# Moving a position table and a weight rounding into a recurrence, and placing a bias tile by DMA

## The chip, the cores and the metric

The program runs on all 8 cores of one Trainium2 chip. Each core has TensorE (PE: matmuls and transposes), VectorE (DVE), ScalarE (ACT), GpSimd (POOL) and SyncE (SP, which here only issues DMAs), 16 DMA engines, an on-chip memory of 128 partitions (SBUF) and eight banks in which TensorE leaves its results (PSUM). Every core works on its own batch element of 512 tokens by 128 features; the cores exchange nothing. The time of a run is that of the slowest core, in device microseconds (us).

## The reference

The network has four layers; each computes `x = x + s * g`, where `s` is an attention branch and `g = silu(...)` a gate branch. Two layers matter here.

```
# layer 0 gate: a recurrence over the 8 batch elements, width 512 x 128
f, i = sigmoid(x_t @ wf + c @ uf + bf), sigmoid(x_t @ wi + c @ ui + bi)
c    = f * c + i * tanh(x_t @ wc + c @ uc + bc)          # 8 steps; then one product with uo and wo

# layer 1 attention: a bias that depends on i - j only
pos  = arange(-n+1, n)[:, None]
h    = silu(layernorm(pos @ w0 + b0, ln0_g, ln0_b))
h    = silu(layernorm(h @ w1 + b1, ln1_g, ln1_b)) @ w2 + b2   # the position table, 16 heads
bias = h[i - j + (n-1)]                                       # 16 x 512 x 512, causal

# layer 1 gate: weights are rounded to -1, 0, 1
scale = max(mean(abs(w)), 1e-8);  w_t = clip(round(w / scale), -1, 1)
g     = gelu(x @ w1_t.T + b1) @ w2_t.T + b2
```

None of the position table, the bias tile and the rounded weights depends on the tokens.

## The kernel before, in words

The program is a row of stages. A stage is one block with code for each engine, written out in order; semaphores order the engines within it, and a barrier of all five engines ends it (`st.end()`). So an engine, SP with its queue of DMAs included, can hold up the whole next stage. The stages that matter here, in order of time:

1. **The recurrent gate** (`recurrent_gate`, from L500). Eight steps of one ring. TensorE multiplies the state `cT` by three 128x128 matrices (L541), having already added the inputs' share for that step into the same banks (`from_input`, L533). ScalarE applies sigmoid, sigmoid, tanh from PSUM (L569). VectorE forms `keep = f * cT` (L608), `i * g` (L610) and the new state (L611). Then come a product with `uo`, one with `wo`, a sum (L618), a tanh (L575) and a silu (L577). SP issues the weights of the next attention and small loads.
2. **The first attention** (`attention_stage`, L664 on), all 16 heads, four query blocks; SP has nothing to do in it.
3. **norm n1** (`norm_stage`): gate times attention, layer norm, transposes. Its ScalarE code waits first for two small loads (a gain and a shift).
4. **The position table** (`position_table`, L979 to L1112): 640 positions in 5 tiles of 128. Layer norm on VectorE and ScalarE, transposes (L1099), a product with `w1` (L1104), again layer norm and transposes, a product with `w2` (L1108, L1110), then the negated table `minus` of 16 partitions (a head each) by 640 values, which is written to DRAM (L1002). Between the two layers VectorE rounds the gate's two weight matrices (L1024 to L1033).
5. **The ternary gate** (`ternary_gate`): products with the rounded weights (L1231, L1240), gelu, silu. SP meanwhile reads the 16 heads' tiles back from DRAM: partition p of `bias_rows` gets the table shifted by p (L1213).
6. **Placing the bias** (`place_bias`): the tiles' rows lie in reverse order, so TensorE multiplies each by a reversal matrix (L1153), ScalarE and VectorE copy the results out in turn (L1165, L1182), POOL masks the diagonal block of each (L1141). VectorE and TensorE also prepare the null key's part (L1174 to L1190, L1157).
7. **The second attention** (`attention_stage` again), causal, which reads `bias`.

Nothing plans or reorders; the order on each engine is that of the code. PSUM bank numbers are left out of names in the profile (`ps`).

Of the kernel before, what the change touches and what calls it, by code (L numbers as in the profile page):

```python
# [16 lines left out]
P = 128  # L17
# [15 lines left out]
NPOS = 640  # L33

# [90 lines left out]
class RecurrenceWork:  # L125


    def __init__(self, nc, ctx, c, w):
# [3 lines left out]
        self.x = sb("x", [P, CORES, QB, D])  # L132
# [14 lines left out]
class PositionWork:  # L147


    def __init__(self, nc, ctx, c, w):  # L150
# [3 lines left out]
        names = ["w0", "b0", "ln0_g", "ln0_b", "b1", "ln1_g", "ln1_b"]  # L154
        self.row = {n: sb(n, [P, D]) for n in names}
        self.w1, self.w2, self.b2 = sb("w1", [P, D]), sb("w2", [P, H]), sb("b2", [H, 1])
        self.minus = sb("minus", [H, NPOS])
        pairs = [(self.row[n][:], row_bcast(w["L1_attn_pb_" + n], D)) for n in names]
        pairs += [(self.w1[:], w["L1_attn_pb_w1"]), (self.w2[:], w["L1_attn_pb_w2"]),
# [258 lines left out]
def norm_all(nc, c, k):  # L418

    with ExitStack() as ctx:  # L420
# [7 lines left out]
        with nc.Block() as block:  # L428
            @block.sync
            def _(sp):  # L430
                c.early.issue(sp, "recurrence")
# [65 lines left out]
def recurrent_gate(nc, c, work, ahead=()):  # L497
# [4 lines left out]
    with ExitStack() as ctx:  # L502
# [3 lines left out]
            "tanhed", "came_ahead", "zeroed", "placed", "picked")  # L506
        wt, bias, bo_row, c_first = work.wt, work.bias, work.bo_row, work.c_first
# [7 lines left out]
        with nc.Block() as block:  # L515
            @block.sync
            def _(sp):
                for dst, src in ahead:
                    sp.dma_start(dst, src).then_inc(came_ahead, 16)
                c.early.issue(sp, "position", "ternary", "router", "delta")  # L520
                if ahead:
                    sp.wait_ge(came_ahead, 16 * len(ahead))

            @block.tensor
            def _(pe):
                pe.wait_ge(loaded, 16 * n_loads)

# [9 lines left out]
                for t in range(CORES):  # L537
# [5 lines left out]
                    if t + 1 < CORES:  # L543
                        from_input(t + 1)

                pe.wait_ge(cready, CORES + 1)
                for q in range(QB):
                    last = nc.tensor.matmul(c.ps[6][:, q * P:(q + 1) * P], cT[:, CORES % 2, q * P:(q + 1) * P],
                                            wt["uo"][:], start=True, stop=True)
                last.then_inc(cu_ready, 1)  # L550
                for b in range(NB):
# [7 lines left out]
                    last.then_inc(h_ready, 1)  # L559

            @block.scalar
            def _(act):
                act.wait_ge(loaded, 16 * n_loads)
                for t in range(CORES):
                    for k, n in enumerate("fic"):
                        act.wait_ge(cpart, 3 * t + k + 1)
                        if t >= 2 and k == 0:
# [3 lines left out]
                                             bias=bias["b" + n][:]).then_inc(gated, 1)  # L571
                for b in range(NB):
                    act.wait_ge(h_added, b + 1)
                    g = c.g[:, b * QB:(b + 1) * QB, :]
                    nc.scalar.activation(g, g, ACT.Tanh).then_inc(tanhed, 1)  # L575
                act.wait_ge(tanhed, NB)
# [3 lines left out]
            def _(pool):  # L580
                k = c.narrow
                nc.gpsimd.memset(k.tops[:], 0.0).then_inc(zeroed, 1)
# [10 lines left out]
            def _(dve):  # L593
                parts = c.ident[:].rearrange("p (h l) -> p h l", l=PACK)[:, :, 0:2]
                belongs = c.narrow.belongs
                nc.vector.tensor_reduce(belongs[:], parts, AX, ALU.add).then_inc(picked, 1)
                dve.wait_ge(picked, 1)
                nc.vector.tensor_copy(c.narrow.pick[:],
                                      belongs[:].unsqueeze(2).broadcast_to([P, HEADS_PER_JOB, P])).then_inc(picked, 1)
                chain = Chain(dve, dve_done)  # L600
                dve.wait_ge(loaded, 16 * n_loads)
                chain.link(nc.vector.memset(keep[:], 0.0))
                nc.vector.tensor_scalar(cT[:, 0, :], keep[:], c_first[:], None, ALU.add).then_inc(cready, 1)
                for t in range(CORES):
# [6 lines left out]
                    nc.vector.tensor_tensor(cT[:, (t + 1) % 2, :], keep[:], i, ALU.add).then_inc(cready, 1)  # L611
                dve.wait_ge(cu_ready, 1)
                nc.vector.tensor_tensor(cu[:], c.ps[6][:].rearrange("p (q d) -> p q d", d=D),
                                        over_blocks(bo_row[:], QB), ALU.add).then_inc(cu_added, 1)
                dve.wait_ge(cu_added, 1)
                for b in range(NB):
# [3 lines left out]
                                            ALU.add).then_inc(h_added, 1)  # L620
        st.end()
# [42 lines left out]
def attention_stage(nc, c, a, b, w):  # L664
# [5 lines left out]
    with ExitStack() as ctx:  # L670
# [37 lines left out]
        with nc.Block(no_gpsimd_drain=True) as block:  # L708
            @block.gpsimd
# [1998 lines left out]
```

## Time and profile before

| what | us |
|---|---|
| time, median of 3 runs | 992.38 (991.03 to 994.07) |
| the profiled execution's own time | 1001.6 |
| its span on the slowest core (core 7) | 999.4 |
| spans of the other cores | 983.7 to 999.3 |
| TensorE / VectorE / ScalarE / POOL busy in that span | 692.6 / 633.8 / 344.0 / 151.7 |

The profiled execution is about 9 us longer than the median of the runs shown; differences between two profiles are to be set against the profile's own time, and then carried over to the median. In a row of the windows view, each engine's busy time in a stretch stands with its number of instructions, then the granted TensorE clock (1.00 is 2.4 GHz, 0.50 is 1.2 GHz), the mean busy share of the 16 DMA engines and the GB/s they moved. In a timeline row the brackets hold how long the engine had been idle and what released it. SPq rows are DMA issues.

### The profile page before, as it was taken

The page shows a single profiled execution, that of the slowest core. Times are in us where ns is not written, and L with a number is a line of the kernel's source. Part 1 is how long each engine was busy: PE and PEld are TensorE (multiplying, and loading weights), DVE is VectorE, ACT ScalarE, POOL GpSimd, SP SyncE. Part 2 cuts the span into 40 slices and gives each one's busy share as a digit, 9 for nine tenths or more (in the row PEclk, how much of TensorE's full clock was granted, in tenths as well). Part 3 has the DMA queues.
Part 4 walks back from the last instruction along what each step waited for, and adds up shares of the span by engine and source line. Part 5 has one row for each costly group of instructions (what it writes and reads, how often), then busy time and mean ns, then how long its engine had stood idle before and what let it go on. Part 6 is the DMA issues. An engine that isn't in the chain of part 4 may idle for free. (4 is left out here: it accounts for less than half of the span.)

```text
span 999.4 us, 13765 instructions; the slowest of 8 cores (983.7 to 999.4 us)
## 1 busy us (share of the span) xinstructions
PE 692.6 (69%) x3994; PEld 405.0 (41%) x3994; DVE 633.8 (63%) x3110; ACT 344.0 (34%) x795; POOL 151.7 (15%) x231
## 2 busy tenths in 40 slices
PE   1697999993388999824745355547304799995996
PEld 0343366662244566611213123224202456663564
DVE  4643465655624667343799999999994456741543
ACT  2233465553333555322311222022202335663321
POOL 0200044340011333110410221021101300000000
PEclk9998999996588588855865677758657768996899
DMA  4230000001170000023000000000002150000000
GB/s 118 73 66 1 1 1 2 2 2 27 26 168 1 1 2 1 2 86 89 0 1 1 0 1 1 1 1 1 1 0 65 40 160 1 2 2 1 1 1 11
DMA packets 32091, 23.94 MB, mean 24 GB/s; under 512 B 6368, under 2 KB 27776, under 8 KB 32016
## 3 DMA queue, kind: packets, MB, share of 16 engines
q1 hardware_dynamic: 32016, 23.05, 9.2%
q8 instruction: 33, 0.54, 0.2%
q14 instruction: 42, 0.34, 0.1%
HBM read 22.74 MB, written 0.30 MB: 23 GB/s over the span
## 5 line engine op out<-in xcount | busy, mean ns | idle before, releaser
L1637 DVE SCALAR_TENSOR_TENSOR l_steps<-d_gram,l_steps 128x30 f32<-128x30 f32 (+3 forms) x510 | 128.7, 252 | 0.2 <-issue 0.2
L1680 PE MATMUL ps<-d_outer,d_minus_beta 128*128 128x512 f32 (+1 forms) x64 | 54.7, 978 | 105.2 <-ACT d_gram L1719 65.3
L717 POOL TENSOR_SCALAR a_probs<-a_probs,a_rinv 128x512 f32<-128x512 f32 (+3 forms) x128 | 76.6, 612 | 154.2 <-DVE a_rinv L903 154.2
L1630 DVE TENSOR_TENSOR_SCAN l_steps<-d_gram,l_steps 128x2 f32<-128x2 f32 x511 | 85.7, 168 | 1.8
L1719 ACT ACTIVATE d_gram<-ps 128x512 f32<-128x512 f32 (+1 forms) x32 | 18.9, 591 | 177.5 <-DVE l_steps L1637 169.6
L1616 DVE TENSOR_SCALAR l_steps<-l_steps 128x1 f32<-128x1 f32 x512 | 74.4, 145 | 3.0 <-ACT d_gram L1719 2.9
L759 PE MATMUL ps<-a_KT,a_QT 64*128 64x512 f32 (+3 forms) x256 | 72.1, 624 | 2.4 <-ACT a_probs L830 1.0
L1680 PEld LDWEIGHTS ps<-d_outer,d_minus_beta 128*128 128x128 f32 x64 | 15.6, 285 | 139.7 <-issue 88.4
L1581 DVE TENSOR_TENSOR_SCAN l_states<-d_one,l_states,d_change 128x16 f32<-128x16 f32 x248 | 70.5, 284 | 0.3
L770 PE MATMUL ps<-ident,a_probs 128*128 128x128 f32 x416 | 64.9, 298 | 2.2 <-POOL a_probs L717 1.0
L770 PEld LDWEIGHTS ps<-ident,a_probs 128*128 128x128 f32 x416 | 47.6, 148 | 44.0 <-POOL a_probs L717 38.4
L890 DVE TENSOR_REDUCE a_top<-ps 128x1 f32<-128x512 f32 x64 | 41.4, 687 | 36.9 <-PE ps L759 36.9
L783 PE MATMUL ps<-a_PT,a_V 128*64 128x128 f32 x832 | 64.6, 297 | 0.0
L830 ACT ACTIVATE a_probs<-ps,a_top 128x512 f32<-128x512 f32 x64 | 43.4, 683 | 41.1 <-DVE a_top L890 41.1
L2406 ACT ACTIVATE a_PT<-ps 128x512 f32<-128x512 f32 (+1 forms) x96 | 45.4, 528 | 34.7 <-PE ps L2250 22.6
L783 PEld LDWEIGHTS ps<-a_PT,a_V 128*64 128x64 f32 x832 | 47.5, 145 | 12.6 <-issue 12.5
L885 DVE CUSTOM_DVE_ANT_0 a_biased<-ps,bias,a_null_s 128x128 f32<-128x128 f32 (+3 forms) x64 | 32.7, 548 | 27.0 <-PE ps L759 27.0
L830 ACT ACTIVATE a_probs<-a_biased,a_top 128x128 f32<-128x128 f32 (+3 forms) x64 | 35.4, 554 | 41.0 <-DVE a_top L885 40.8
L1659 POOL TENSOR_TENSOR d_outer<-l_key 128x512 f32<-128x512 f32 (+1 forms) x32 | 32.9, 1038 | 60.6 <-PE ps L1680 37.0
L1705 PEld LDWEIGHTS ps<-l_w,d_hT 128*128 128x128 f32 x256 | 38.8, 239 | 8.2 <-issue 5.6
L918 DVE COPY a_PT<-ps 128x512 f32<-128x512 f32 (+3 forms) x64 | 37.1, 580 | 7.7 <-PE ps L770 7.7
L1705 PE MATMUL ps<-l_w,d_hT 128*128 128x128 f32 x256 | 38.1, 320 | 2.2 <-ACT d_hT L1732 2.2
(403 smaller groups left out, 1387.5 us busy)
## 6 DMA issues: line engine op xcount, KB each, us to landing
bias_rows<-table SPq DMA_DIRECT2D x16, 256.0 KB, 9.9
l_w<-in_L_ffn_W_dram SPq DMA_DIRECT2D x16, 256.0 KB, 5.0
g_x<-in_all_latents_dram SPq DMA_DIRECT2D x8, 256.0 KB, 4.7
l_wg<-in_L_ffn_wg_dram SPq DMA_DIRECT2D x8, 192.0 KB, 5.2
l_wu<-in_L_ffn_wu_dram SPq DMA_DIRECT2D x8, 192.0 KB, 5.0
l_wd<-in_L_ffn_wd_dram SPq DMA_DIRECT2D x8, 192.0 KB, 5.2
a_wq<-in_L_attn_Wq_dram SPq DMA_DIRECT2D x2, 512.0 KB, 3.6
a_wo<-in_L_attn_Wo_dram SPq DMA_DIRECT2D x2, 512.0 KB, 7.3
```

What stands on the lines that cost most here:

```text
L717: nc.gpsimd.tensor_scalar(probs[:, n % PROBS, 0:width], probs[:, n % PROBS, 0:width], rinv[:, n:n + 1], 1.0, ALU.mult, ALU.mult).then_inc( ...
L759: nc.tensor.matmul(c.ps[n % S_BANKS][:, 0:a.keys(m) * P], queries, keys, start=True, stop=True).then_inc(scored, 1)
L770: last = nc.tensor.transpose(c.ps[T_BANK + side][:, k * P:(k + 1) * P], probs[:, n % PROBS, k * P:(k + 1) * P], c.ident[:])
L783: last = nc.tensor.matmul(c.ps[O_BANK + group % 2][DH * side:DH * (side + 1), (m % GROUP) * P:(m % GROUP + 1) * P], a.values(w, m, side, k ...
L830: nc.scalar.activation(probs[:, n % PROBS, 0:width], src, ACT.Exp, bias=top[:, n:n + 1], scale=-1.0 if a.bias is not None else 1.0, accum_ ...
L1581: pieces.append(lambda d=d, start=start: nc.vector.tensor_tensor_scan(k.states[:, j, d, :], one[:], change[:, d, :], start, ALU.mult, ALU. ...
L1616: chain.mark(nc.vector.tensor_scalar(share, k.r[:, t:t + 1], -CLAMP, CLAMP, ALU.max, ALU.min))
L1630: chain.mark(nc.vector.tensor_tensor_scan(pair(S + t + 1, S), row[:, s:s + 2], pair(t, 2 * S + 1), 0.0, ALU.mult, ALU.add))
L1637: last = nc.vector.scalar_tensor_tensor(out=k.r[:, rest], in0=row[:, s + 2:n], scalar=share, in1=k.r[:, rest], op0=ALU.mult, op1=ALU.add)
L1680: nc.tensor.matmul(c.ps[gram_banks[j % 2]][:, 0:CHUNK * width(j)], minus_beta[:], outer[:, j % 2, :, 0:width(j)], start=True, stop=True).t ...
L1705: last = nc.tensor.matmul(c.ps[4 + d % 2][:, q * P:(q + 1) * P], hT[:, d % 2, f, q * P:(q + 1) * P], k.w2[:, d, f, :], start=f == 0, stop= ...
L2406: nc.scalar.activation(PT[:, late % 2, hl, part_at[part]:part_at[part] + widths[part]], c.ps[exp_banks[n % 3]][:, 0:widths[part]], ACT.Exp ...
```

## The change

- In the recurrent gate's stage, the code of the position table and of the rounding is spread over the eight steps: the first layer norm before step 0, then after the state of a step is made, a piece per step on VectorE; on TensorE five transposes after the inputs of step 1, a two-column product after those of step 2, five products with `w1` after those of step 3, five transposes after those of step 7, and the product with `w2` at the end. ScalarE applies the norm's gain and shift from PSUM (they become columns) with an identity and a sigmoid, and VectorE multiplies the two (`silu_of`).
- The loads of the position and ternary weights are issued one stage earlier, those of the second attention's weights in norm n1.
- The table in DRAM becomes (16, 128, 640): in the first attention, SP writes each head's 640 values 128 times (4 DMAs of 4 heads), waits, and reads the bias tile back with a row step of 639 values (16 DMAs), so that each row comes out in its place and no reversal is needed.
- The stages `position_table` and `place_bias` are gone. POOL's 16 masks and the null key's preparation go into the ternary gate's stage.
- `bias` takes the place in SBUF of the recurrence's input tiles.

```diff
@@ class PositionWork
-        names = ["w0", "b0", "ln0_g", "ln0_b", "b1", "ln1_g", "ln1_b"]
+        names, columns = ["w0", "b0", "b1"], ["ln0_g", "ln0_b", "ln1_g", "ln1_b"]
@@ norm_all
-                c.early.issue(sp, "recurrence")
+                c.early.issue(sp, "recurrence", "position", "ternary")
@@ recurrent_gate, sync and tensor
-                c.early.issue(sp, "position", "ternary", "router", "delta")
+                c.early.issue(sp, "router", "delta")
...
                     if t + 1 < CORES:
                         from_input(t + 1)
+                    if t == 0:
+                        turn_hidden(0)
+                    if t == 1:
+                        pe.wait_ge(pos_opened, 1)
+                        pe.wait_ge(summed, 2)
+                        nc.tensor.matmul(c.ps[7][:, 0:2], c.ones[:], row_sum[:], start=True, stop=True).then_inc(spread, 1)
+                    if t == 2:
+                        pe.wait_ge(scale_read, 1)
+                        second_hidden()
+                    if t == 6:
+                        turn_hidden(1)
...
+                pe.wait_ge(pos_silued, 2)
+                for bank, part, n in parts:
+                    last = nc.tensor.matmul(c.ps[6 + bank][0:H, 0:n], position.w2[:], hidT[:, part], start=True,
+                                            stop=True)
+                last.then_inc(pos_made, 1)
@@ recurrent_gate, scalar
+                    if t == 0:
+                        open_hidden(0)
+                    if t == 4:
+                        root_of(1)
+                open_hidden(1)
                 for b in range(NB):
                     act.wait_ge(h_added, b + 1)
                     g = c.g[:, b * QB:(b + 1) * QB, :]
                     nc.scalar.activation(g, g, ACT.Tanh).then_inc(tanhed, 1)
+                act.wait_ge(pos_made, 2)
+                for bank, part, n in parts:
+                    nc.scalar.activation(position.minus[:, part], c.ps[6 + bank][0:H, 0:n], ACT.Identity,
+                                         bias=minus_b2[:], scale=-1.0).then_inc(table, 1)
@@ recurrent_gate, vector, after the state of step t
+                    if t == 0:
+                        dve.wait_ge(ternary.loaded, 16 * ternary.n_loads)
+                        for i, m in enumerate(mats):
+                            nc.vector.tensor_reduce(row_sum[:, i:i + 1], m, AX, ALU.add,
+                                                    apply_absolute_value=True).then_inc(summed, 1)
+                    if t == 1:
+                        silu_of(0)
+                    if t == 2:
+                        dve.wait_ge(spread, 1)
...
+                        round_to_ternary(0)
+                    if t == 3:
+                        dve.wait_ge(pos_made, 1)
...
+                        statistics()
+                    if t == 4:
+                        round_to_ternary(1)
+                    if t == 5:
+                        normalise(1)
...
+                silu_of(1)
@@ attention_stage (minus is given for the first attention only)
+            if minus is not None:
+                @block.sync
+                def _(sp):
+                    for h in range(0, H, HEADS_PER_WRITE):
+                        sp.dma_start(c.table[h:h + HEADS_PER_WRITE],
+                                     minus[h:h + HEADS_PER_WRITE, :].unsqueeze(1).broadcast_to([HEADS_PER_WRITE, P, NPOS])
+                                     ).then_inc(c.table_written, 16)
+                    sp.wait_ge(c.table_written, 16 * H // HEADS_PER_WRITE)
+                    for h in range(H):
+                        sp.dma_start(c.bias[:, h, :], bass.AP(tensor=c.table.tensor,
+                                                              offset=c.table.offset + h * P * NPOS + P - 1,
+                                                              ap=[[NPOS - 1, P], [1, S]])).then_inc(c.bias_placed, 16)
@@ ternary_gate
+                pool.wait_ge(c.bias_placed, 16 * H)
+                for h in range(H):
+                    diag = c.bias[:, h, S - P:S]
+                    nc.gpsimd.affine_select(out=diag, in_=diag, compare_op=ALU.is_ge, fill=MASKED, base=0,
+                                            pattern=[[-1, P]], channel_multiplier=1).then_inc(masked, 1)
...
+                    if b > 0:
+                        pe.wait_ge(gelued, 1)
+                        pe.wait_ge(k.loaded, 16 * k.n_loads)
+                        pe.wait_ge(picked, 2)
+                        for t in range(H * DH // P):
+                            last = nc.tensor.matmul(c.ps[0][0:H, 0:D], k.null_pick[:, t, :], k.wo[:, t, :],
+                                                    start=t == 0, stop=t == H * DH // P - 1)
+                        last.then_inc(null_made, 1)
@@ layer1
-        position_table(nc, c, position, ternary, ahead=weights)
-        rows = table_rows(c, ctx.enter_context(nc.sbuf_tensor("bias_rows", [P, H, S], F32)))
-        ternary_gate(nc, c, ternary, rows)
-        a.bias = ctx.enter_context(nc.sbuf_tensor("bias", [P, H, S], F32))
-        place_bias(nc, c, rows, a.bias, k)
+        k.loaded, k.n_loads = c.early.add("attention", weights), len(weights)
+        norm_stage(nc, c, "n1", True, second=(w["L1_attn_ln_g"], w["L1_attn_ln_b"]), early=("attention",))
+        ternary_gate(nc, c, ternary, k)
+        a.bias = c.bias
```

On TensorE, in the gate's ring, this is what stands in a row before, from the inputs of step 3 to the state's products of step 4 (`allT` the inputs, `g_cT` the state):

```order
L541 MATMUL ps<-g_cT,g_uc 128x512
L533 MATMUL ps<-allT,g_wf 128x512
L533 MATMUL ps<-allT,g_wi 128x512
L533 MATMUL ps<-allT,g_wc 128x512
L541 MATMUL ps<-g_cT,g_uf 128x512
L541 MATMUL ps<-g_cT,g_ui 128x512
```

and this stands there now (`bias` is the place of the inputs, `pb_w` is `w1`, `g_hidT` the turned hidden layer):

```order
L579 MATMUL ps<-g_cT,g_uc 128x512
L571 MATMUL ps<-bias,g_wf 128x512
L571 MATMUL ps<-bias,g_wi 128x512
L571 MATMUL ps<-bias,g_wc 128x512
L562 MATMUL ps<-pb_w,g_hidT 128x128 x5
L579 MATMUL ps<-g_cT,g_uf 128x512
L579 MATMUL ps<-g_cT,g_ui 128x512
```

Five products have moved in ahead of the state's products of step 3; ahead of those of steps 1 and 7 stand five transposes each, ahead of those of step 2 one product of two columns.

On SP, from the gate's last load past the first attention to the loads of norm n1, before:

```order
L77 DMA l_in_bv<-in_L_attn_bv_dram 128x1
L515 UNCONDITIONAL_BRANCH
L278 UNCONDITIONAL_BRANCH
L281 DMA n_a_gain<-in_L_attn_ln_g_dram 128x1
L281 DMA n_a_shift<-in_L_attn_ln_b_dram 128x1
```

and now, with the first attention's piece (L868 to L876) between:

```order
L537 UNCONDITIONAL_BRANCH
L868 UNCONDITIONAL_BRANCH
L871 DMA table<-pb_minus 512x1x640 x4
L876 DMA bias<-table 128x512 x16
L866 UNCONDITIONAL_BRANCH
L281 UNCONDITIONAL_BRANCH
L284 DMA n_a_gain<-in_L_attn_ln_g_dram 128x1
L284 DMA n_a_shift<-in_L_attn_ln_b_dram 128x1
L78 DMA a_wq<-in_L_attn_Wq_dram 128x1024
```

Twenty DMAs now stand ahead of norm n1's two loads, and the sixteen of them that read wait for the four that write.

## Rows read from the trace of the kernel before

**Rows 1.** Spans and granted clock of the cores.
```profile
core 3: 990.9 us, clock 0.812
...
core 7: 999.4 us, clock 0.796
```

**Rows 2.** Windows of core 7: stages 1, 2, 4, 5 and 6.
```profile
42.40:95.30 52.90, 45.71 (x112) 20.70 (x112) 20.27 (x30) 20.09 (x28) 5.32 (x13) 0.99 0.31 65
95.30:233.10 137.80, 133.00 (x1008) 82.90 (x1008) 76.08 (x148) 71.35 (x177) 44.02 (x65) 0.98 0.01 1
...
244.90:274.40 29.50, 8.03 (x26) 5.01 (x27) 19.68 (x63) 8.93 (x14) 0.14 (x1) 0.50 0.18 44
274.40:286.80 12.40, 9.55 (x40) 5.85 (x40) 0.69 (x1) 5.83 (x7) 0.00 (x0) 0.83 0.89 179
286.80:308.20 21.40, 17.59 (x48) 8.06 (x48) 8.35 (x15) 5.04 (x9) 5.97 (x18) 0.92 0.36 93
```

**Rows 3.** The same view, most of the second attention: core 0, then core 7.
```profile
309.00:426.00 117.00, 97.95 (x717) 62.43 (x715) 75.17 (x309) 61.49 (x215) 36.27 (x68) 0.84 0.01 2
309.00:426.00 117.00, 110.42 (x717) 69.77 (x716) 70.30 (x286) 59.20 (x209) 33.18 (x64) 0.76 0.01 2
```

**Rows 4.** Timeline, a step of the gate's ring: start, duration, instruction, idle before it.
```profile
62.33 0.69 DVE L611 TENSOR_TENSOR g_cT<-g_keep,g_gate 128x512 f32<-128x512 f32 x1
...
64.32 0.69 ACT L569 ACTIVATE g_gate<-ps,g_bf 128x512 f32<-128x512 f32 x1 [2.75 <-PE ps L541]
...
65.04 0.69 DVE L608 TENSOR_TENSOR g_keep<-g_gate,g_cT 128x512 f32<-128x512 f32 x1 [2.02 <-ACT g_gate L569]
...
66.75 0.69 DVE L610 TENSOR_TENSOR g_gate<-g_gate 128x512 f32<-128x512 f32 x1 [1.02 <-ACT g_gate L569]
...
67.48 0.69 DVE L611 TENSOR_TENSOR g_cT<-g_keep,g_gate 128x512 f32<-128x512 f32 x1
```

**Rows 5.** Groups of instructions, position table stage (244.9 to 274.4): count | busy us, mean ns.
```profile
L1099 PE MATMUL ps<-ident,pb_hid 128*128 128x128 f32 x10 | 2.7, 430 | 11.8 <-ACT pb_hid L1077 11.8
L1104 PE MATMUL ps<-pb_w,pb_hidT 128*128 128x128 f32 x10 | 2.5, 437 | 0.9 <-ACT pb_hidT L1080 0.9
L1108 PE MATMUL ps<-pb_hidT,pb_w 128*16 128x512 f32 x2 | 1.9, 1048 | 0.9 <-ACT pb_hidT L1080 0.9
...
L1065 DVE TENSOR_TENSOR pb_hid<-pb_hid,pb_ln_g 128x640 f32<-128x640 f32 x2 | 1.7, 826 | 0.1
```

**Rows 6.** Timeline, the end of the gate's stage on ScalarE.
```profile
91.71 0.63 ACT L575 ACTIVATE g<-g 128x512 f32<-128x512 f32 x1 [4.39 <-DVE g L618]
92.36 1.28 ACT L577 ACT_TABLE_LOAD   x1
93.65 0.63 ACT L577 ACTIVATE g<-g 128x512 f32<-128x512 f32 x1
```

**Rows 7.** Groups of instructions, the placing stage (286.8 to 308.2).
```profile
L1141 POOL TENSOR_SCALAR_AFFINE_SELECT bias<-bias 128x128 f32<-128x128 f32 x16 | 5.5, 345 | 12.5 <-DVE bias L1182 6.8 <-ACT bias L1165 5.5
...
L1157 PE MATMUL ps<-a_wo,a_null_pick 128*16 128x128 f32 x16 | 1.9, 273 | 1.1 <-DVE a_null_pick L1190 1.1
```

**Rows 8.** Waits of SP over the span: us in total, times, longest.
```profile
SPq L708 <- PEq L708: 251.8, 2, 136.7
```

**Rows 9.** DMA view, 42 to 66 us: GB/s by slices of 0.6 us; a load.
```profile
GB/s 0 0 109 212 410 410 307 314 157 123 335 278 286 274 237 163 106 184 137 88 65 96 159 7 232 257 171 124 100 70 20 80 107 28 79 32 1 0 0 0
...
l_in_bk<-in_L_attn_bk_dram SPq DMA_DIRECT2D x1, 0.5 KB, 2.0
```

**Rows 10.** DMA view, 272 to 276 us: the old table write, KB, us from issue to landing.
```profile
table<-pb_minus SPq DMA_DIRECT2D x1, 40.0 KB, 1.7
```

**Rows 11.** Window over the 16 reads of the table (core 7).
```profile
274.90:293.60 18.70, 14.06 (x48) 7.58 (x47) 1.52 (x3) 6.87 (x9) 1.08 (x4) 0.81 0.96 215
```

**Rows 12.** Timeline: issue of the 16 reads; ScalarE's start in norm n1.
```profile
235.98 1.28 ACT L364 ACT_TABLE_LOAD   x1 [3.63 <-DVE n_root_x L338]
...
274.92 9.98 SPq L1213 DMA_DIRECT2D bias_rows<-table  x16
```

More of the change, by code:

```diff
@@ L33 @@
 NPOS = 640
+HEADS_PER_WRITE = 4
 class Stage:
@@ L158, in __init__ @@
         pairs = [(self.row[n][:], row_bcast(w["L1_attn_pb_" + n], D)) for n in names]
+        pairs += [(self.column[n][:], column(w["L1_attn_pb_" + n])) for n in columns]
         pairs += [(self.w1[:], w["L1_attn_pb_w1"]), (self.w2[:], w["L1_attn_pb_w2"]),
@@ L494, in __init__, with recurrent_gate @@
         self.tops = sb("tops", [P, 2, QB, HEADS_PER_JOB, PACK])
-def recurrent_gate(nc, c, work, ahead=()):
+def recurrent_gate(nc, c, work, position, ternary, ahead=()):
     with ExitStack() as ctx:
@@ L603, in _ @@
                 nc.vector.tensor_scalar(cT[:, 0, :], keep[:], c_first[:], None, ALU.add).then_inc(cready, 1)
+                dve.wait_ge(position.loaded, 16 * position.n_loads)
+                dve.wait_ge(pos_ready, 1)
+                for t in range(tiles):
+                    chain.mark(nc.vector.scalar_tensor_tensor(out=hid[:, t, :], in0=position.row["w0"][:],
+                                                              scalar=pos[:, t:t + 1], in1=position.row["b0"][:],
+                                                              op0=ALU.mult, op1=ALU.add))
+                chain.wait()
+                statistics()
+                normalise(0)
                 for t in range(CORES):
@@ new lines, in _ @@
+                    if t == 3:
+                        dve.wait_ge(pos_made, 1)
+                        for bank, n in ((0, 4), (1, 1)):
+                            chain.mark(nc.vector.tensor_tensor(
+                                hid[:, 4 * bank:4 * bank + n, :],
+                                c.ps[6 + bank][:, 0:n * P].rearrange("p (t d) -> p t d", d=D),
+                                over_blocks(position.row["b1"][:], n), ALU.add))
+                        chain.wait()
+                        statistics()
@@ L620, in _ @@
                                             ALU.add).then_inc(h_added, 1)
+                silu_of(1)
+                chain.wait()
         st.end()
@@ L947, in __init__, with layer0 @@
         self.wo = sb("wo", [P, a.tiles, D]) if wo is None else wo
-def layer0(nc, c, w, recurrence, xaT):
+def layer0(nc, c, w, recurrence, position, ternary, xaT):
     with ExitStack() as ctx:
@@ L1258, in ternary_gate, with layer1 @@
         st.end()
-def layer1(nc, c, w, position, ternary, xaT):
+def layer1(nc, c, w, ternary, xaT):
     with ExitStack() as ctx:
@@ L2625, in build @@
         c.table_written = c.early.sem("table")
-        c.rows_loaded = [c.early.sem(f"rows{i}") for i in range(2)]
+        c.bias_placed = c.early.sem("bias")
         with ExitStack() as early, ExitStack() as first:
```

329 lines of the change are left out of this document (114 added, 215 removed).

## The prediction, made before the changed kernel was run

> **What bounds the kernel now.** I began with the spans of the cores: the profiled execution took 1001.6 us, its span is core 7's 999.4 [rows 1], and the table of runs has a median of 992.4, 9.2 less. All sums below are differences against the profile's own stages and are then carried over to 992.4. Next came the windows by stage [rows 2]. The two stages that the change deletes are the position table, 29.5 us with no engine busy for more than 19.7, and the placing, 21.4 us with TensorE busy for 17.6. They stand between barriers, so their whole length is on the path: 50.9 us. The first attention is 137.8 us with TensorE busy for 133.0 and the DMA engines for 1%; SP waits 136.7 us in it [rows 8]. So there is a resource with nothing to do, and the question is whether what goes to it fits.
>
> The gate's stage (52.9 us, TensorE 45.7) is read in the timeline [rows 4]. The new state (L611) starts at 62.33 and again at 67.48: a step lasts 5.15 us. TensorE has six products of 512 columns in it and was busy for 45.7 of the stage's 52.9 us [rows 2], so I read it as having no room inside a step. VectorE has two gaps, 2.02 before `keep` and 1.02 before `i * g`, together 3.04; ScalarE has one of 2.75.
>
> **The change, part by part.**
>
> *Removed:* 29.5 + 21.4 = 50.9 us [rows 2].
>
> *Gate's stage, ring.* What goes to TensorE lengthens the ring by its own duration, since TensorE sets the period. Ten transposes took 2.7 us at half clock [rows 5]; the gate's stage ran at 0.99 [rows 2], so five lie between 0.7 (halved with the clock) and 1.35 (not at all). I take 1.0, twice: 2.0. Five products with `w1` took 2.5 at half clock, 1.25 at full. The two-column product I put at 0.3, between nothing and half a 0.69 us instruction. Sum 3.6. On VectorE a rounding is five instructions on 512 columns at 0.69 at the most [rows 4], 3.5 us, against gaps of 3.04: 0.4 over, which the products that TensorE runs in the same step cover. If TensorE's additions cost nothing, this term would be exposed, about 0.4 a piece; if the pieces do not fit the gaps (the rounding stands whole before `keep`, whose gap is 2.02, 3.5 - 2.02 = 1.5 over), each of the five VectorE pieces can cost up to those 1.5. ScalarE's square root between steps 4 and 5 needs a table load of 1.28 and another one back [rows 6], 2.6 with itself about 2.8, against an idle 2.75: hidden, barely. Its four readings of the transposes in step 0 (two of 0.69, two shorter) fit the same gap. The first layer norm must be ready before step 0's gates; its loads are issued a stage earlier and VectorE waits for gates there, so I count nothing, and up to 3 us if not.
>
> *Gate's stage, tail.* From the tanh to the last silu 2.6 us passed (91.71 to 94.28, [rows 6]). Now between them stand VectorE's product of 640 columns (0.83, as L1065), the product with `w2` (640 columns where 512 took 1.9 at half clock: 1.2 at full), two copies on ScalarE (0.69 and about 0.3), the table load 1.28 and the silu 0.63: 4.9, so +2.3. With 0.4 for the new hand-overs the stage grows by 3.6 + 2.3 + 0.4 = 6.3 us; bounds 4 (only the products, tail half hidden) and 13 (every VectorE piece exposed).
>
> *Ternary gate.* The null key's product (16 instructions, 1.9 us) now stands between the last up and down products; TensorE was busy for 9.55 of 12.4 us there, so between 0 and 1.9: I take 1.1. POOL's 16 masks, 5.5 us [rows 7], run beside 12.4 us in which POOL did nothing: hidden, as long as the bias has landed. Norm n1 gets four more DMA issues behind its small loads: nothing.
>
> *The copied table.* This decides the sign. The write is 16 x 128 x 640 x 4 bytes = 5.24 MB, and every byte of it is read out of 16 partitions, four side by side per DMA. SP can issue it once the first attention begins, 95.3 + 6.3 = 101.6. Then it waits, and issues 16 reads in 10.0 us [rows 12], whose 4.2 MB landed 18.7 us after the first issue, the DMA engines 96% busy [rows 11]. The attention ends at 233.1 + 6.3 = 239.4, so SP is in time if its write lands within 239.4 - 101.6 - 10.0 - about 2.8 (landing, barrier) = 125 us: 42 GB/s. No row shows a transfer of this shape. From above: 16 DMA engines moved 410 GB/s at best [rows 9], 25.6 each, 13 us. From below: the old table write, the only one out of these partitions, moved 40 KB in 1.7 us [rows 10], 24 GB/s, 218 us. But a load of 0.5 KB took 2.0 us [rows 9], so those 1.7 us are all fixed cost; the bytes themselves cost little, and 24 is a floor and not a rate. I take the value between: the outermost count of the new DMA is four heads, each a row of its own; if four engines work at 25.6 each, that is 102 GB/s and 51 us, 74 us before it is needed. Then all of the write, the reads and the landing lie beside the attention's products, and cost nothing. Both ends stay in the range.
>
> The Trainium skill speaks against this choice. Its page *SBUF — State Buffer* (section "Door 1: The DMA port swizzle (why `[64,N]` ≈ `[32,N]`)") says that partitions that lie side by side in fours share one port, and gives 27.6 GB/s for a transfer on partitions 0 to 3. By it each of the four DMAs would be confined to one port, the write would take 190 us, and the sum would be about 1020 in place of 949. *DMA: Bandwidth & Descriptors* (section "Rules for kernel authors") says that an outermost count below 16 confines a DMA to as many engines, by which the sum stays at 949. No run yet shows either.
>
> *Sum:* -50.9 + 6.3 + 1.1 = -43.5. From 992.4: **948.9 us** (against the profile's own time 958.1).
>
> **The rivals.**
>
> *One lane: slower.* If four neighbouring partitions give their bytes at the rate of one engine only, 25.6 GB/s, the write takes 205 us and lands at about 308.6 (218 us and 321.6 by the floor of rows 10). SP's reads are issued by 318.6, and since SP must reach the barrier like all engines, norm n1 starts at about 319.4 in place of 239.4: +80.0. Its two small loads queue behind the reads, which need 18.7 - 10.0 = 8.7 us more to land, where ScalarE wanted them 2.9 us after the stage's start (235.98 against 233.1, [rows 12]): +5.9. Total -43.5 + 80.0 + 5.9 = +42.4: 1035 us, 1048 by the floor. For it: the four rows of a DMA are neighbours, and no row of the trace shows several engines reading such rows at once. Against it: the 1.7 us of [rows 10]. It decides from 125 us (42 GB/s) on; break-even with the kernel before is at 125 + 43.5 - 5.9 = 163 us, 32 GB/s. Between them, 949 to 992, I see no mechanism that gives just that rate: a small chance.
>
> *The ring overruns.* The VectorE pieces, which stand whole between a state and its next `keep`, push the chain by 1.5 a piece, and the stage grows by 13 in place of 6.3: 956. Against: the gaps of [rows 4] sum up to nearly what a piece needs.
>
> *The clock.* In the second attention core 7 was granted 0.76 and core 0 0.84, and TensorE was busy for 110.4 against 98.0 us with the same 717 products [rows 3]: 12.4 us on the core that sets the time. If no core falls so, the next longest core counts, core 3 with 990.9 [rows 1], 8.5 less: 940. If more denser work before it makes a fall deeper, the same size again is lost: 961.
>
> **How the numbers follow.** Hidden write with the ring as summed: 0.56, own range 938 to 957. Hidden, with overrun or deeper clock (956 to 961): 0.07. In between (125 to 163 us of write): 0.02. One lane (1010 to 1045): 0.29. Slower than that: 0.06. A difference of 0.3%, 3 us, is about what a measurement of this kernel can tell from none. Faster 0.64, same 0.01, slower 0.35. The low end is the clock's case, 938. The high end must reach into the one-lane case until at most 0.2 is left out: 1038.
>
> **What would show it.** In the profile after: a write of the table in the first attention with 100 GB/s for about 51 us (one lane: 26 for 200); SP's wait in it as short, and the other engines' end of that stage within 1 us of TensorE's last product; no stages between norm n1 and the ternary gate, and none after it; the gate's stage at 59.2 us, its steps 1, 2, 3 and 7 longer by 1.0, 0.3, 1.25 and 1.0 and the others 5.15; ternary gate 13.5. The forecast is wrong if the DMA engines are still at one digit of a steady low rate when TensorE has gone idle in the first attention, or if the steps with roundings are the long ones.

## The result, and the profile after

The changed kernel takes 1034.4 us (median of 4, 1033.3 to 1036.7) against 991.95 of the kernel before in the same comparison: a ratio of 1.0428, 95% interval 1.0403 to 1.0452, 42.4 us slower. The forecast was 949. The time lies on the rival "one lane", for which 1035 had been worked out. A kernel also has slower runs, in which the cores of one die, or pairs of cores, are granted less clock; where the kernel before is given below as 1004.5 or 1023.7, all its runs were of that kind.

Two views show it at once. SP's waits, the row that has no counterpart before (there SP's one long wait was for the barrier, [rows 8]):

```profile
SPq L876 <- DMA table<-pb_minus: 96.2, 1, 96.2
```

And the timeline around the end of the first attention on core 7 (start, duration, instruction, idle time before it and its releaser):

```profile
103.21 110.93 SPq L871 DMA_DIRECT2D table<-pb_minus  x4
...
238.25 0.28 ACT L1028 ACTIVATE s<-ps 128x128 f32<-128x128 f32 x1 [4.71 <-PE ps L977]
...
310.40 10.65 SPq L876 DMA_DIRECT2D bias<-table  x16
...
321.99 0.34 SPq L284 DMA_DIRECT2D n_a_gain<-in_L_attn_ln_g_dram  x1
322.02 1.40 POOL L302 TENSOR_TENSOR g<-s,g 128x256 f32<-128x256 f32 x2 [92.50 <-POOLq L55]
```

The attention's last instruction on data ends at 238.5. SP's four writes, issued from 103.21, have landed only at 310.4, when SP goes on to the reads, 207 us later: 5.24 MB / 207 us = 25.3 GB/s. Then come the 16 reads, and only at 322 can the next stage begin. Even the issue of four writes took 110.93 us. The write is seen in the windows of core 7, after (columns as in [rows 2]):

```profile
43.66:91.50 47.84, 46.28 (x118) 21.30 (x118) 34.34 (x86) 23.20 (x35) 5.12 (x14) 1.00 0.17 49
91.50:102.83 11.33, 4.93 (x20) 3.77 (x20) 2.78 (x4) 4.74 (x8) 0.00 (x0) 0.68 0.00 0
102.85:322.00 219.15, 131.72 (x1008) 82.44 (x1008) 76.04 (x148) 71.56 (x177) 44.02 (x65) 0.81 0.26 36
322.00:337.20 15.20, 2.67 (x9) 1.22 (x9) 7.26 (x34) 5.54 (x13) 1.40 (x2) 0.50 0.69 191
337.20:350.80 13.60, 11.38 (x56) 7.29 (x57) 3.85 (x8) 6.11 (x8) 4.96 (x17) 0.84 0.00 0
350.80:459.40 108.60, 101.62 (x718) 63.84 (x718) 68.48 (x274) 57.81 (x206) 33.77 (x65) 0.87 0.01 1
```

The first attention has the same 1008 matmuls and 131.7 us of TensorE (133.0 before, [rows 2]), but lasts 219.2 us in place of 137.8. The ledger of the two profiles, stage by stage on core 7:

| stage | before | after | difference |
|---|---|---|---|
| up to the gate's stage | 42.5 | 43.7 | +1.2 |
| gate | 52.9 | 59.2 | +6.3 |
| first attention | 137.8 | 219.2 | +81.3 |
| position table, placing | 50.9 | none | -50.9 |
| norm n1 and ternary gate | 24.2 | 28.8 | +4.6 |
| second attention | 115.8 | 108.7 | -7.1 |
| all that follows | 575.4 | 575.5 | 0 |
| span | 999.4 | 1034.9 | +35.5 |

The second attention's -7.1 is put down to the clock and not to the change: it was 0.76 on core 7 before [rows 3] and 0.87 after, and cores 0 to 5 of the kernel before, which were granted more, needed 104 to 106 us there, where the eight cores after needed 106 to 109. It explains most of why the two profiles differ by 35.5 and the medians by 42.4.

### The profile page after: what moved, and what is told of

The parts are those of the page before. It is cut to its first block and busy times, and to the rows that moved or that the text cites. A ratio compares the mean times of both kernels' runs of the same rounds, so it can differ in the third digit from the quotient of the medians.

```text
span 1034.9 us, 13629 instructions; the slowest of 8 cores (1024.6 to 1034.9 us)
## 1 busy us (share of the span) xinstructions
PE 661.0 (64%) x3962; PEld 389.7 (38%) x3962; DVE 625.6 (60%) x3098; ACT 339.1 (33%) x787; POOL 150.4 (15%) x229
## 5 line engine op out<-in xcount | busy, mean ns | idle before, releaser
L353 PE MATMUL ps<-ident,xn 128*128 128x128 f32 x16 | 5.3, 434 | 126.0 <-ACT xn L373 126.0
L930 PE MATMUL ps<-a_KT,a_QT 64*128 64x512 f32 (+3 forms) x256 | 69.1, 598 | 2.2 <-ACT a_probs L1001 1.0
L941 PE MATMUL ps<-ident,a_probs 128*128 128x128 f32 x416 | 62.0, 289 | 4.6 <-ACT a_PT L1014 3.3
L941 PEld LDWEIGHTS ps<-ident,a_probs 128*128 128x128 f32 x416 | 45.6, 144 | 43.9 <-POOL a_probs L888 38.8
L954 PE MATMUL ps<-a_PT,a_V 128*64 128x128 f32 x832 | 61.8, 288 | 0.0
L1001 ACT ACTIVATE a_probs<-ps,a_top 128x512 f32<-128x512 f32 x64 | 43.5, 685 | 40.9 <-DVE a_top L1061 40.9
L314 DVE TENSOR_TENSOR x<-x,g 128x256 f32<-128x256 f32 x6 | 3.5, 590 | 88.3 <-POOL g L302 88.2
L353 PEld LDWEIGHTS ps<-ident,xn 128*128 128x128 f32 x16 | 2.3, 203 | 127.9 <-DVE xn L326 127.9
L954 PEld LDWEIGHTS ps<-a_PT,a_V 128*64 128x64 f32 x832 | 45.3, 140 | 12.0 <-issue 11.8
L1001 ACT ACTIVATE a_probs<-a_biased,a_top 128x128 f32<-128x128 f32 (+3 forms) x64 | 35.5, 556 | 34.0 <-DVE a_top L1056 33.9
L1631 POOL TENSOR_TENSOR d_outer<-l_key 128x512 f32<-128x512 f32 (+1 forms) x32 | 33.0, 1042 | 58.7 <-PE ps L1652 35.5
```

The source lines that it names most:

```text
L930: nc.tensor.matmul(c.ps[n % S_BANKS][:, 0:a.keys(m) * P], queries, keys, start=True, stop=True).then_inc(scored, 1)
L941: last = nc.tensor.transpose(c.ps[T_BANK + side][:, k * P:(k + 1) * P], probs[:, n % PROBS, k * P:(k + 1) * P], c.ident[:])
L954: last = nc.tensor.matmul(c.ps[O_BANK + group % 2][DH * side:DH * (side + 1), (m % GROUP) * P:(m % GROUP + 1) * P], a.values(w, m, side, k ...
L1001: nc.scalar.activation(probs[:, n % PROBS, 0:width], src, ACT.Exp, bias=top[:, n:n + 1], scale=-1.0 if a.bias is not None else 1.0, accum_ ...
```

## The experiments

The question was what holds the write at 25 GB/s: how many DMA engines have a share, the rewriting of one source row, DRAM, or the four neighbouring partitions. The expectations call the first the engine theory, the third the total theory and the last the lane theory. Times are compared only with those of kernels that ran beside them, and the rates are read in the profiles.

**Experiment 1, one write** (kernel before beside experiments 1 to 4: median 1023.7, 1002 to 1063.5).

```diff
-HEADS_PER_WRITE = 4
+HEADS_PER_WRITE = 16
```

> The table is written by one DMA of 16 heads in place of four DMAs of 4 heads; all else as in the changed kernel. Changed kernel: 207 us for 5.24 MB, 25 GB/s. Lane theory (four neighbouring partitions share one lane of about 25 GB/s, so the rate is 25 times the number of such groups that a DMA reads at once): four groups, about 101 GB/s, 52 us, landed at about 157; SP is in time, no engine idles at the end of the first attention, time about 992 - 50.9 + 1.2 (stage before) + 6.3 + 1.2 = 950. Engine theory (each DMA engine needs about 410 ns for such a row of 2.5 KB, 6.3 GB/s each; the old write had 4 engines, this one 16): the same, 101 GB/s and 950. Total theory (writing this table to DRAM goes at 25 GB/s whatever the source): 207 us, 1034.

972.3 us (971.0 to 977.7). The write took 55 us, from its issue to the first read:

```profile
104.22 0.68 SPq L871 DMA_DIRECT2D table<-pb_minus  x1
159.06 10.94 SPq L876 DMA_DIRECT2D bias<-table  x16
```

**Experiment 2, the same four DMAs on heads that lie four apart.**

```diff
-for h in range(0, H, HEADS_PER_WRITE):
-    sp.dma_start(c.table[h:h + HEADS_PER_WRITE], minus[h:h + HEADS_PER_WRITE, :]...)
+for h in range(4):
+    sp.dma_start(c.table[h:16:4], minus[h:16:4, :]...)
```

> Still four DMAs of 4 heads, the same bytes and rows, but DMA i takes the heads i, i+4, i+8, i+12, which lie four partitions apart, in place of four neighbours. Lane theory: each DMA reads from four lanes, 101 GB/s, 52 us, 950. Engine theory (four engines at 6.3 GB/s): still 25 GB/s, 207 us, 1034. Total theory: 1034.

972.6 us (972.0 to 976.2). The four writes took 53 us:

```profile
103.78 27.62 SPq L871 DMA_DIRECT2D table<-pb_minus  x4
156.41 10.48 SPq L876 DMA_DIRECT2D bias<-table  x16
```

**Experiment 3, one head a DMA.**

```diff
-HEADS_PER_WRITE = 4
+HEADS_PER_WRITE = 1
```

> Sixteen DMAs of one head each: each reads one partition 128 times, with an outermost count of 128 in place of 4. Lane theory: one lane at a time at best, as the DMAs go in order: 25 GB/s, 207 us, 1034 (faster only if DMAs behind one another overlap on other lanes). Engine theory (now more engines than four have a share): up to 101 GB/s, 52 us, 950. Total theory: 1034.

1009.1 us (1006.5 to 1012.6).

**Experiment 5, two writes of eight neighbours** (`HEADS_PER_WRITE = 8`; kernel before beside experiments 5 to 8: 1004.5, 1001.2 to 1007.2).

> Two DMAs of 8 neighbouring heads each, all else as in the changed kernel. So far: 4 neighbours 25 GB/s, 16 neighbours 100, 4 heads four partitions apart 104, a single head 28. Lane theory: 8 neighbours are two lanes, 51 GB/s, 103 us; SP's reads are issued by about 220, before the attention ends at 239, so nothing waits: the time is that of the kernels with 16 heads or strided heads. A theory in which only partitions apart from one another by four help, or in which more than four engines on neighbours collide, gives 25 to 35 GB/s and a wait like the changed kernel's.

One run, 966.7 us. SP's reads are issued at 211.9, before the attention ends, so nothing waits for the write. The time is still 5.0 above the median of experiment 7, the kernel with 16 heads a DMA: the first attention lasts 143 to 148 us on its cores against 139.5 to 141.7 there.

The changed kernel and these four are read in the same window of each, 110 to 150 us, while the write goes on. The last two columns are the busy share of the 16 DMA engines and GB/s. The changed kernel:

```profile
110.00:150.00 40.00, 38.04 (x202) 19.62 (x200) 22.65 (x43) 21.92 (x51) 10.05 (x15) 1.00 0.24 25
```

Four heads, four apart (experiment 2):

```profile
110.00:150.00 40.00, 38.32 (x142) 18.31 (x142) 18.85 (x34) 18.28 (x41) 7.25 (x11) 0.82 0.26 104
```

One head a DMA (experiment 3):

```profile
110.00:150.00 40.00, 38.33 (x146) 18.42 (x146) 18.85 (x34) 18.62 (x42) 8.04 (x12) 0.82 0.91 27
```

Eight neighbours (experiment 5):

```profile
110.00:150.00 40.00, 38.04 (x161) 18.33 (x159) 20.33 (x37) 19.40 (x45) 8.13 (x12) 0.95 0.47 50
```

Sixteen neighbours (experiment 1):

```profile
110.00:150.00 40.00, 38.33 (x141) 18.13 (x141) 18.66 (x34) 18.32 (x41) 7.06 (x11) 0.82 0.93 100
```

The changed kernel and experiment 2 differ in which partitions, and with them which heads of the table in DRAM, stand together in a DMA. Both have a quarter of the engines busy (0.24 and 0.26 of 16, four engines), and one moves 25 GB/s and the other 104. So the engine theory and the total theory fall, and so does any cost of reading one row 128 times over. Experiment 3 has nearly all engines busy (0.91) and moves 27: many engines on one partition are worth as much as four on four neighbours. Experiments 5 and 1 give the count: 4, 8, 16 neighbours, 25, 50, 100 GB/s, one lane of 25 for each group of four. The busy share does not tell this: it is 0.91 at 27 GB/s and 0.93 at 100.

One rival goes along with the partitions in all these runs: four neighbouring heads are also 1.31 MB side by side in DRAM, and the limit could be 25 GB/s into such a stretch. No experiment separates the two, but the last DMA of the kernel speaks against it (KB, us from issue to landing, in the profile after):

```profile
out_dram<-x SPq DMA_DIRECT2D x1, 256.0 KB, 2.3
```

It writes 256 KB side by side in DRAM, out of 128 partitions, in 2.3 us, 114 GB/s; at 25 it would need 10.5.

The Trainium skill, *SBUF — State Buffer*, section "Door 1: The DMA port swizzle (why `[64,N]` ≈ `[32,N]`)", says that four neighbouring partitions share one port of about 27 GB/s and 0 to 15 reach four of them: these runs agree, with 25 and 100 to 104. *DMA: Bandwidth & Descriptors*, section "Rules for kernel authors", says that the outermost count bounds the engines; the shares 0.24, 0.47 and 0.93 for counts of 4, 8 and 16 agree too, but here it did not set the rate.

Experiment 3 landed faster than 207 us all the same: SP's reads are issued at 281.97 after 178.6 us (29 GB/s), and its time lies between the two cases, 37 us above experiment 1. Its DMA view from 103 to 283 us, in slices of 4.5 us, shows when:

```profile
GB/s 26 27 27 27 27 31 27 27 27 27 35 32 27 31 27 28 27 29 31 36 44 40 27 27 27 31 27 27 27 54 56 26 31 27 27 27 26 27 28 19
```

The rate rises above 31 at three places only, where the bytes moved so far, added up over the slices, come to about 1.3, 2.6 and 3.9 MB. These are the ends of the fourth, eighth and twelfth head, where the next DMA reads from the next group of four. That two DMAs on two lanes overlap there for a while fits; it was not tested by itself.

**Experiment 4, the table written once.**

```diff
-minus[h:h + HEADS_PER_WRITE, :].unsqueeze(1).broadcast_to([HEADS_PER_WRITE, P, NPOS])
+minus[h:h + HEADS_PER_WRITE, :]                      # into row 0 of each head alone
-offset=c.table.offset + h * P * NPOS + P - 1, ap=[[NPOS - 1, P], [1, S]]
+offset=c.table.offset + h * P * NPOS, ap=[[1, P], [1, S]]
```

> The table is written once (4 DMAs of 4 heads, 40 KB together) and the 16 reads go with a row step of +1, so that rows of the bias come out in the reverse order: what this leaves out is the right order of the bias rows. All the rest of the change stays. This is the time with the copy's cost taken away, for every theory: 950 (942 if no core's granted clock falls in the second attention). If it is above 960, then the moved instructions cost more than the gate's, n1's and ternary stages of the profile show.

971.5 us (950.8 to 977.4), against 972.3 and 972.6 of experiments 1 and 2. What experiment 4 leaves out is the right order of the bias rows. The median is above the 960 that the expectation had named as the sign of dearer instructions. The run of 950.8, which is the profiled one, shows that it is something else. In it all cores end between 941.1 and 949.0; in the others some cores, mostly in pairs, end at 961 to 976 and the rest at 940 to 949. Windows of the first attention, experiment 4's core 3 first:

```profile
141.00:161.00 20.00, 20.00 (x189) 13.21 (x187) 13.64 (x29) 12.71 (x33) 8.51 (x13) 1.00 0.01 2
161.00:181.00 20.00, 20.00 (x177) 13.34 (x175) 12.26 (x25) 11.16 (x30) 7.79 (x12) 1.00 0.01 2
```

and experiment 1's core 6:

```profile
144.00:164.00 20.00, 20.00 (x152) 12.73 (x148) 11.32 (x23) 9.94 (x26) 6.79 (x10) 0.81 0.83 111
164.00:184.00 20.00, 20.00 (x152) 13.24 (x151) 9.53 (x21) 9.41 (x25) 6.79 (x10) 0.81 0.58 172
```

At a granted clock of 0.81 TensorE, busy all the time, gets 152 matmuls done in 20 us and not 177 to 189. In experiment 1's own profile all eight cores wrote the same table at the same time, and the first attention lasts 159 us on the four cores with 0.81 and 139 to 142 on the four others. Experiment 4 moved no DMA of the table in its windows above and had cores that ended at either time in its other runs, and so had the kernel before beside it. So the write is not the reason for these 20 us; what is stays open.

A hidden write is not quite free, though, and its shape matters. Here is the first attention on core 0, with the same granted clock, first in experiment 2 (four engines busy with the write), then in experiment 1 (sixteen), and the idle time in the middle of the latter:

```profile
101.23:237.60 136.37, 131.68 (x1008) 82.41 (x1008) 76.03 (x148) 71.32 (x177) 43.98 (x65) 0.99 0.21 71
```

```profile
103.80:242.90 139.10, 132.18 (x1008) 82.47 (x1008) 76.04 (x148) 71.31 (x177) 43.98 (x65) 0.99 0.46 69
...
159.22 0.54 PE L954 MATMUL ps<-a_PT,a_V 128*64 128x128 f32 x5 [2.17 <-issue]
```

On the cores that kept the clock, the stage lasts 136.4 to 137.1 us in experiment 4 and 136.4 to 136.7 in experiment 2, but 139.1 to 141.7 in experiment 1. TensorE once stands idle for 2.17 us in experiment 1, at the end of the write, and not in experiment 2; what it waits for there the profile does not show.

**Experiments 7 and 8, one write and the changed kernel again**, side by side (kernel before 1004.5).

> The kernel with one DMA of 16 heads once more, to be compared with the kernel before on another chip if the call goes to one, and with the two others of this call. Lane theory: 950 against a kernel before of 992, a ratio of 0.958; if two cores' granted clock falls in one of the attentions, up to 972. Rival (the gain is taken back by a lower clock that the denser work brings): ratio over 0.97 with granted clocks below those of the kernel before in the second attention.

961.7 us (960.4 to 981.9), 42.8 less than the kernel before: ratio of the medians 0.957. Cores 0 to 3 were granted about 0.80 in the kernel before, mostly 0.81 here; on cores 4 to 7, at 0.81 to 0.83 in both, the difference is 39 (medians 986.6 and 947.8).

> The changed kernel as it is, beside the others of this call: 1034, about 84 above the kernel with one DMA (80 us of waiting in the first attention and 3.4 in norm n1, whose small loads queue behind the reads). If the difference is 60 or less, part of the wait is given back by the clock or by other stages.

1040.9 us (1039.6 to 1043.1), 79.2 above experiment 7. Nothing lies between the two but the number of heads a DMA. The stages norm n1 and ternary gate together are in experiment 8's profile, then in experiment 7's:

```profile
325.30:352.80 27.50, 13.34 (x64) 8.32 (x65) 11.13 (x42) 11.40 (x21) 6.41 (x19) 0.68 0.35 107
```

```profile
248.20:273.70 25.50, 14.13 (x65) 8.56 (x65) 11.14 (x42) 11.65 (x21) 6.39 (x19) 0.73 0.20 49
```

27.5 against 25.5: 2.0 of the 79.2 us (3.3 by the profile of the comparison, 28.8 against 25.5) are norm n1's small loads behind the reads; nearly all else, 77.1, is the later start of norm n1 (325.3 and 248.2), the wait for the write.

**Experiment 6, the silu's product first**, with one write.

```diff
+                silu_of(1)
                 dve.wait_ge(cu_ready, 1)
                 nc.vector.tensor_tensor(cu[:], ...)
...
-                silu_of(1)
```

> One DMA of 16 heads, and VectorE's product of the second silu (L703) stands ahead of the sum with uo (L769) in place of behind the last sum, so that the product with w2 can follow at once on TensorE. In the profile of the kernel with one DMA, VectorE was idle for 1.1 to 1.5 us ahead of both sums, and from the last sum to the end of the silu 7 us passed, of which 2.5 wait for the product with w2. My theory of the tail (the silu product, then the w2 product, then the copies are in series and each is exposed): 1.5 to 2.4 us less than the kernel with one DMA in the same call. Rival: the tail is bound by the granted clock and the tables of ScalarE: no difference, within 0.5 us.

960.2 us (959.7 to 965.0), 1.5 less than experiment 7 by the medians; the two ranges overlap, so the times alone do not show the 1.5. The tail does: from the last state to the first product of the attention 8.24 to 8.28 us pass on the five cores that kept the full clock in it, and 9.76 to 9.80 on such cores in experiment 7. That is 1.5 less, the low end of what was expected. The tail's timeline in experiment 6 shows the mechanism:

```profile
97.35 0.83 DVE L703 TENSOR_TENSOR g_hidT<-g_hidT,g_lin 128x640 f32<-128x640 f32 x1 [0.62 <-ACT g_hidT L624]
97.78 1.06 PE L606 MATMUL ps<-g_wo,xnT 128*128 128x128 f32 x8
98.10 0.68 DVE L770 TENSOR_TENSOR g_cu<-ps,g_bo_row 128x512 f32<-128x512 f32 x1
98.77 1.25 PE L611 MATMUL ps<-g_hidT,pb_w 128*16 128x512 f32 x4
98.95 0.69 DVE L775 TENSOR_TENSOR g<-ps,g_cu 128x512 f32<-128x512 f32 x1 [0.17 <-PE ps L606]
99.67 0.63 ACT L652 ACTIVATE g<-g 128x512 f32<-128x512 f32 x1 [2.35 <-DVE g L775]
100.21 0.91 ACT L655 ACTIVATE pb_minus<-ps,g_minus_b 16x512 f32<-16x512 f32 x2
```

The product with `w2` (L611) now runs on TensorE before the tanh, and ScalarE goes from the tanh (99.67) to the copies of the table without a wait; in the profile after, it waited 1.41 there. By the medians this is 44.4 us under the kernel before and 80.7 under the changed one.

**Experiments 9 and 10, the ring.** Both with one write.

```diff
-                        round_to_ternary(0)      # step 2
...
-                        round_to_ternary(1)      # step 4
```

> The kernel with one DMA of 16 heads, from whose gate ring the two pieces of the rounding are left out (the ternary gate then multiplies by the unrounded weights). In the changed kernel's profile the steps from state to state took 5.53, 5.08, 6.27, 5.14, 5.15, 5.15, 5.70 us; the pieces of the rounding, 3.7 and 3.1 us of VectorE, lie in the third and the fifth. My step (TensorE sets the ring, the rounding is hidden): the third stays at 6.2 to 6.3 and the fifth at 5.15, on a core with granted clock 1.00 in the ring. Rival (VectorE sets them): the third falls to 5.2 to 5.6.

```diff
-                    for t in range(tiles):
+                    for t in [*range(tiles)] * 2:
                         last = nc.tensor.matmul(c.ps[6 + t // 4]..., hidT[...], position.w1[:], ...)
```

> The kernel with one DMA of 16 heads, with the five products with w1 issued twice into the same place (10 halves more). If TensorE sets the third step, it grows by the products' own time, 1.25 at full clock by the estimate, from 6.27 to about 7.4, the other steps stay. Rival (VectorE's rounding of 3.7 us set it, the products were hidden): it grows by less than 0.5.

One run each, beside one of the kernel before with 994.8 us: 953.7 us for experiment 9, whose gate multiplies by unrounded weights, and 957.5 for experiment 10.

The new states (L733) in the profile after, in experiment 9 and in experiment 10 (the third step runs between the two L733 rows of each; for experiment 10 on core 0, whose granted clock in the ring is 1.00):

```profile
64.06 0.69 DVE L733 TENSOR_TENSOR g_cT<-g_keep,g_gate 128x512 f32<-128x512 f32 x1
...
70.33 0.69 DVE L733 TENSOR_TENSOR g_cT<-g_keep,g_gate 128x512 f32<-128x512 f32 x1
```

```profile
63.41 0.69 DVE L733 TENSOR_TENSOR g_cT<-g_keep,g_gate 128x512 f32<-128x512 f32 x1
...
69.69 0.69 DVE L733 TENSOR_TENSOR g_cT<-g_keep,g_gate 128x512 f32<-128x512 f32 x1
```

```profile
61.95 0.69 DVE L733 TENSOR_TENSOR g_cT<-g_keep,g_gate 128x512 f32<-128x512 f32 x1
...
62.88 2.39 PE L562 MATMUL ps<-pb_w,g_hidT 128*128 128x128 f32 x20
...
69.33 0.69 DVE L733 TENSOR_TENSOR g_cT<-g_keep,g_gate 128x512 f32<-128x512 f32 x1
```

6.27 with the rounding, 6.28 without it: it is hidden. The fifth step, with the second piece, is 5.15 in both. With the products twice the third step is 7.38, which is 1.11 more, as expected: TensorE sets it, and a set of five products costs 1.1 us. On cores 2 and 3, whose granted clock in the ring was 0.93, the step took more (8.25 on core 2, which set that run's time).

## Why the prediction was wrong, point by point

- **The copied table** was the step that failed: "if four engines work at 25.6 each, that is 102 GB/s and 51 us". Four engines did work (share 0.24), at 6.3 GB/s each. The value was taken because the outermost count is four; but what was counted were engines, and the limit lies in the partitions they read from. The argument for it, that the old write's 1.7 us were "all fixed cost", was nearly true and did not bear on the case: that write read 16 partitions, four lanes, and 40 KB need 0.4 us at 100 GB/s. It never showed four neighbours. The sentence on the Trainium skill's *SBUF — State Buffer* gave 190 us; the write took 207.
- **The rival "one lane"** had the write at 205 us (207), norm n1's start at 319.4 (322.0, of which 1.2 come from ahead of the gate), the total at 1035 (1034.4). Its term of 5.9 for the small loads measured 2.0 to 3.3: ScalarE got its loads 7.4 us after the stage's start and not after 8.7, and its table load of 1.28 fitted into that wait. That its total fits to 1 us is partly luck: 1.3 more of wait and 1.2 ahead of the gate stand against 2.6 less here. The stated range reached 1038 only because it took this rival in; that it holds 1034.4 says nothing for the hidden write that was forecast.
- **The hidden case** had -43.5. With 16 heads in one DMA the kernel is 42.8 below the kernel before by the medians and 39 on the cores whose clock is alike (experiment 7). On these, cores 4 to 7, the gate's stage grew by 5.8 against the profile before and all from norm n1 to the second attention shrank by 49.8 (forecast 6.3, and 50.9 - 1.1 = 49.8). What the sum did not have is about 3 us more in the first attention and, against cores 4 and 5 of the profile before, some 4 in the second.
- **The gate's stage**, 6.3 expected, 6.3 measured (59.2), but by two errors that cancel. The ring grew by 2.05 and not 3.6 (88.08 - 52.11 before, 91.47 - 53.45 after): the transposes cost 0.46 and 0.55 rather than 1.0 each, the two-column product nothing, the products with `w1` 1.1. The tail grew by 4.1 and not 2.7 (2.3 and 0.4 for the hand-overs): the silu product, the product with `w2` and the copies lie in series as summed, but TensorE's granted clock was 0.68 from 91.5 us on, and the products with `uo` took 2.06 us in place of 1.16, those with `wo` 1.83 in place of 1.06. That is 1.7 of it, which the sum had at full clock. Cores that kept the full clock there (experiments 4, 5, 9 and 10) needed 9.75 to 9.80 us from the last state to the attention, 2.4 more than the 7.34 before, so the terms of the tail were about right and the clock was missing; after, all eight cores needed 11.3 to 12.0. Why it fell there is open. The rows of that tail, after:

```profile
92.22 2.06 PE L597 MATMUL ps<-g_uo,g_cT 128*128 128x128 f32 x8 [2.23 <-DVE g_cT L733]
...
96.62 0.81 DVE L703 TENSOR_TENSOR g_hidT<-g_hidT,g_lin 128x640 f32<-128x640 f32 x1
...
97.48 1.25 PE L611 MATMUL ps<-g_hidT,pb_w 128*16 128x512 f32 x4 [1.59 <-DVE g_hidT L703]
...
98.77 0.93 ACT L655 ACTIVATE pb_minus<-ps,g_minus_b 16x512 f32<-16x512 f32 x2 [1.41 <-PE ps L611]
99.72 1.28 ACT L658 ACT_TABLE_LOAD   x1
101.02 0.63 ACT L658 ACTIVATE g<-g 128x512 f32<-128x512 f32 x1
```

- **Hidden work.** The rounding (experiment 9), the square root's table loads (steps 5 and 6 at 5.15), POOL's masks (4.96 of 13.6 us) were hidden as forecast. The ternary stage took 13.6 (13.5 forecast).
- **The clock's rival** exists, and was larger than the 8.5 to 12.4 us of the sum: 20 us between the cores of one run in experiments 1 and 2, in the first attention and not in the second. It also took the 1.7 us in the tail, and over 4 us in the ring of cores 0 to 3 in the profiles of experiments 5 to 8 (42.0 to 43.0 us at 0.87 to 0.90, where all cores of the changed kernel's profile had 38.02 at 1.00). It did not decide here, since the wait of 81 us is there at either clock.
- 1.2 us ahead of the gate's stage were not in the sum. The stage's first wait, for the batch elements' loads, ended at 20.06 after and at 18.82 before; the difference may be from run to run, as the later profiles of kernels with the change start the stage at 42.6 to 43.9.
- **The chances** were 0.64 for faster and 0.29 for one lane. No row spoke for four lanes out of four neighbours, and the only evidence on that very shape was what the Trainium skill's *SBUF — State Buffer* says of partitions 0 to 3. Equal chances would have been the most that the rows bore.

## What to carry to other kernels

Writes out of partitions 0 to 15 were limited here by how many groups of four partitions a DMA touched, 25 GB/s each. Before moving megabytes out of a small tile, count those groups, and let a DMA take rows from different groups: one DMA over 16 rows turned 207 us into 55, four DMAs with a stride of four into 53. Of the two the stride was the better neighbour, as it kept four engines busy and not sixteen. A transfer that is to hide beside work needs its own sum: bytes by the rate of its shape, against the length of the work less all that is queued behind it. A short old transfer whose time is nearly all fixed cost says nothing on the rate of a long one.

## What the runs showed of the hardware that was not expected

The DMA engines' busy share says little about throughput: 0.91 with 27 GB/s, 0.93 with 100, 0.26 with 104 and 0.24 with 25. A long transfer on four DMA engines took nothing from the attention beside it: 136.4 to 136.7 us in experiment 2 where the clock held, 136.4 to 138.0 before. The same bytes on sixteen engines made the stage 139 to 142. And the time for which SP was held in issuing the writes followed their rate: 110.9 us for four DMAs at 25 GB/s, 27.6 for four at 104, while one DMA with all the bytes was issued in 0.68. What stands behind several slow transfers in a queue can start late, even where it needs no wait of its own.
